# Int4 weights ahead of G, residual traffic on SyncE's queue, thresholds on GpSimd, output halves in sequence, in an 8-core two-layer block

## The chip, the cores and the metric

One Trainium2 chip, all 8 cores. Each core computes one of the 8 sequences (2048 rows of 1024), with all weights, and the cores exchange nothing. The metric is the device time in microseconds (us) of the slowest core. A profiled execution gives the span, the time from the first to the last instruction of one core.

## The reference, cut to what matters

Two layers, each with a normalisation and two branches added to the residual stream:

```
xn = layernorm(x)
x  = x + decayed_linear_attention(xn; Wq, Wk, Wv, Wo, Wd) * out_scale
       + xn @ int4(kernel) + bias + (xn @ a) @ b
xn = layernorm(x)
x  = x + alpha * (chunked decayed memory read(xn; W_write)) @ W_read.T
       + relu(xn @ tern(W1).T + b1) @ tern(W2).T + b2

int4(w) = clip(round(w / s), -8, 7) * s,  s = max|w| / 7
tern(W) = clip(round(W / (mean|W| + 1e-5)), -1, 1)
```

In the first layer row t attends to rows s > t: scores q.k, times the s-dependent decay to the power s-t-1. In the second the memory read, unrolled, is a sum over rows s < t with weight gamma^(t-s-1). The int4 scale needs the maximum over the whole matrix, the ternary thresholds the mean over each whole matrix, before a single element can be quantised.

## The kernel before

It is written engine by engine. `Queue.do` and `Queue.quiet` (L45, L51) append an instruction to the program of an engine, `Chan.dma` (L79) appends a DMA to the program of the engine that issues it, and `emit` (L55) writes each program out in that order: before an instruction, the waits for the semaphores that it depends on, on the same engine. So every engine, SyncE (`sp`) included, works strictly in the order of these calls, and nothing overtakes an instruction that waits.

Storage: XN is the normalised input, transposed; V the value rows; P the masked scores; XR holds four residual blocks of 128 rows (xr[0..3]); R[0..5] are six weight buffers of 16 KB a partition that are used again and again. PSUM is a ring of eight banks handed out by `take()` in program order; a bank is free once its evictor (`freed[b]`) is done.

Layer 0. Wv and Wo are multiplied into Wvo; 16 row blocks are normalised and transposed (`ln0_a` to `ln0_c`), and `vproj` makes V. Then G = Wq.T Wk / 32 (L457, 16 groups of 8 matmuls, evicted by ScalarE), the decay logits (`ldt`, L473 to L477, VectorE and ScalarE in turn), the int4 kernel (L480 to L501: four loads on SP, four maxima on VectorE, a cross-partition maximum on GpSimd, a round trip through DRAM to spread it over the partitions, two VectorE passes over each of four pieces), and `lora` (L505: a 16-row matmul whose bank is added to the int4 kernel, giving Wf). Then `gproj(0)` (8 groups) and the loop over four row tiles j of 512 rows: `scores0(j)` (a group for each column block i >= 4j, a mask made by VectorE and ScalarE, the product on VectorE), `gproj(j + 1)`, and four output blocks `out0(c)`.

`out0(c)` (L618) accumulates 8 matmuls with Wf and 16 - c with V for each half of 512 columns, alternating between the halves; VectorE adds both banks to xr (L647), `ln_stats` (L301) takes the statistics, ScalarE makes 1/std (L310, L311), VectorE normalises (L318), ScalarE (L657) and GpSimd (L658) make the residual x + xn + b2 that layer 1 needs, and GpSimd's queue stores it to res_d (L659). `resid_load(c + 4)` (L611) then loads the next x block into the same buffer on GpSimd's queue, and GpSimd adds the bias b0 (L614). `turn1` (L665) is the transpose on PE of an earlier block and its copy to XN.

Besides that, `stat_unit` (L536) is called 32 times: it loads 1 MB of W1 or W2 on SP into one of four slots (R[0], R[1], free only once the last `lora` has read the int4 kernel from them) and sums |w| on ScalarE (L551). Three calls stand after `gproj(0)`, one after every second score group of tiles 0 and 1, three after each output block of tile 0 and after block 4, by which all 32 are done. At tile 2 `thresholds` (L557) adds up, crosses partitions on GpSimd (L560), goes through DRAM and ends in three small VectorE operations (L563 to L565); W_write and W_read are loaded then. In tile 3 `quant(2)` follows each output block: a unit of quantisation is a 512 KB load on SP (L707), a compare on VectorE (L709) and a second pass (L715) that runs after the next unit's compare. Stage buffers are three pieces of P at first; from unit 9 on the four XR buffers join them, each once its last residual store has landed.

Layer 1. Wp = W_write.T W_read, V again, `quant(36)`, then for each tile `scores1`, 32 `ffn1` groups and four `out1` blocks; 21 more units are quantised after the first `ffn1` group. `scores1(0)` needs VectorE for its masks (L817), which stand in VectorE's program behind those 36 units.

## Time and profile before

| | us |
|---|---|
| median of 3 runs | 1145.24 (1144.12 to 1146.22) |
| the profiled execution, its own time | 1145.7 |
| its span, slowest core (core 4) | 1144.2 |
| spans of the other cores | 1127.9 to 1141.9 |
| PE busy | 1028.4 (90%) |
| VectorE, ScalarE, GpSimd busy | 377.8, 296.0, 114.9 |
| mean DMA rate | 113 GB/s |

Times below are in us from the start of the span, on core 4. A row of a timeline is: start, length, engine, line, operation, output <- input with its shapes, how often; in brackets how long the engine was idle before it and what released it. PE is the matmul unit, PEld its weight loads, DVE is VectorE, ACT ScalarE, POOL GpSimd, SP SyncE; a trailing q means the queue of the engine. PEclk is the clock granted to PE, 1.00 being 2.4 GHz and 0.50 being 1.2 GHz.

### The profile page before, as it was taken

The page shows a single profiled execution, that of the slowest core. Times are in us where ns is not written, and L with a number is a line of the kernel's source. Part 1 is how long each engine was busy: PE and PEld are TensorE (multiplying, and loading weights), DVE is VectorE, ACT ScalarE, POOL GpSimd, SP SyncE. Part 2 cuts the span into 40 slices and gives each one's busy share as a digit, 9 for nine tenths or more (in the row PEclk, how much of TensorE's full clock was granted, in tenths as well). Part 3 has the DMA queues.
Part 4 walks back from the last instruction along what each step waited for, and adds up shares of the span by engine and source line. Part 5 has one row for each costly group of instructions (what it writes and reads, how often), then busy time and mean ns, then how long its engine had stood idle before and what let it go on. Part 6 is the DMA issues. An engine that isn't in the chain of part 4 may idle for free.

```text
span 1144.2 us, 12846 instructions; the slowest of 8 cores (1127.9 to 1144.2 us)
## 1 busy us (share of the span) xinstructions
PE 1028.4 (90%) x4912; PEld 474.8 (41%) x4912; DVE 377.8 (33%) x568; ACT 296.0 (26%) x465; POOL 114.9 (10%) x100
## 2 busy tenths in 40 slices
PE   1599971999899868589999999999999999999998
PEld 0245430444444434234444444444444444444443
DVE  0289127232325325578999102000030000300000
ACT  0234320494673312133333100330003200033000
POOL 4000004001224531450000000000000000000000
PEclk9999995999899988879999999999999999999999
DMA  8986111793992258358777111001110012100000
GB/s 190 169 203 181 59 41 56 249 321 100 323 312 75 74 98 178 129 193 295 254 241 248 40 61 69 1 1 42 69 37 1 1 37 74 37 1 1 19 19 37
DMA packets 36699, 129.70 MB, mean 113 GB/s; under 512 B 3712, under 2 KB 4096, under 8 KB 34592
## 3 DMA queue, kind: packets, MB, share of 16 engines
q1 hardware_dynamic: 24304, 97.66, 26.0%
q0 software_dynamic: 11328, 29.43, 11.5%
q10 hardware_dynamic: 1008, 1.80, 0.6%
q8 instruction: 40, 0.66, 0.2%
q14 instruction: 19, 0.16, 0.0%
HBM read 124.75 MB, written 16.78 MB: 124 GB/s over the span
## 4 chain that ended last, share of the span: by engine, by line
PE 71%; DMA 16%; POOL 6%; DVE 3%; issue 2%; ACT 1%; DVEq 0%; POOLq 0%; ACTq 0%
PE pb L224 45%; PE pb L872 24%; DMA res_d<-XR 6%; DMA XR<-x 6%; DMA R<-WoT 3%; POOL XR L658 2%; POOL XR L614 2%; DMA col<-bnc 1%; PE pb L639 1%; PE pb L329 1%; POOL R L81 1%; DVE R L501 1%; DVE col L489 1%; DVE R L500 0%; DVE xnat L318 0%
## 5 line engine op out<-in xcount | busy, mean ns | idle before, releaser
L224 PE MATMUL pb<-XN,R 128*128 128x512 bf16 x1280 | 279.2, 381 | 0.0
L872 PE MATMUL pb<-R 128*128 128x512 fp8e4 x1024 | 223.6, 379 | 0.0
L837 ACT ACTIVATE R<-pb,smallS 128x512 bf16<-128x512 f32 x128 | 88.0, 687 | 391.4 <-PE pb L224 391.4
L224 PEld LDWEIGHTS pb<-XN,R 128*128 128x128 fp8e4 (+1 forms) x1280 | 125.4, 98 | 151.6 <-issue 2.7
L224 PE MATMUL pb<-R,XN 128*128 128x512 bf16 (+3 forms) x832 | 178.1, 375 | 0.4 <-ACT R L359 0.4
L879 DVE TENSOR_TENSOR XR<-pb,XR 128x512 f32<-128x512 f32 x32 | 20.6, 686 | 436.9 <-PE pb L872 436.9
L872 PEld LDWEIGHTS pb<-R 128*128 128x128 bf16 x1024 | 100.2, 98 | 120.8
L224 PEld LDWEIGHTS pb<-R,XN 128*128 128x128 bf16 x832 | 81.8, 101 | 89.6 <-issue 3.7
L224 PE MATMUL pb<-R 128*128 128x512 bf16 x320 | 75.7, 400 | 0.0
L329 PE MATMUL pb<-identS,xnat 128*128 128x128 bf16 x256 | 23.0, 243 | 48.6 <-DVE xnat L318 48.5
L551 ACT ACTIVATE R<-R 128x2048 f32<-128x2048 f32 x32 | 60.8, 1899 | 5.5 <-DMA R<-W2T 5.5
L639 PE MATMUL pb<-V,P 128*128 128x512 bf16 x272 | 61.3, 379 | 0.0
L872 PE MATMUL pb<-V,P 128*128 128x512 bf16 x272 | 61.3, 379 | 0.0
L639 PE MATMUL pb<-R,XN 128*128 128x512 bf16 x256 | 60.9, 393 | 0.0
L224 PE MATMUL pb<-XN 128*128 128x512 bf16 (+3 forms) x320 | 59.5, 347 | 0.0
L359 ACT CAST V<-pb 128x512 bf16<-128x512 f32 x64 | 37.4, 584 | 53.6 <-PE pb L224 53.5
L224 PEld LDWEIGHTS pb<-R 128*128 128x128 bf16 x320 | 32.7, 103 | 41.1 <-issue 7.6
L367 PE MATMUL pb<-R 128*128 128x512 bf16 x64 | 19.4, 457 | 30.2 <-DMA R<-WoT 30.2
L658 POOL TENSOR_TENSOR XR<-XR,b2r 128x1024 f32<-128x1024 f32 x16 | 38.5, 2407 | 77.1 <-ACT XR L657 77.0
L614 POOL TENSOR_TENSOR XR<-XR,R 128x1024 f32<-128x1024 f32 x16 | 38.0, 2377 | 73.5 <-DMA XR<-x 73.5
L590 DVE TENSOR_TENSOR P<-pb,R 128x512 bf16<-128x512 f32 (+3 forms) x40 | 24.5, 612 | 62.2 <-PE pb L224 26.2
L647 DVE TENSOR_TENSOR XR<-pb,XR 128x512 f32<-128x512 f32 x32 | 20.6, 686 | 71.5 <-PE pb L639 58.4
(88 smaller groups left out, 636.2 us busy)
## 6 DMA issues: line engine op xcount, KB each, us to landing
R<-W1T SPq DMA_DIRECT2D x16, 1024.0 KB, 8.3
R<-W2T SPq DMA_DIRECT2D x16, 1024.0 KB, 12.5
P<-W1T SPq DMA_DIRECT2D x18, 512.0 KB, 5.0
XR<-W2T SPq DMA_DIRECT2D x18, 512.0 KB, 4.7
XR<-x SPq DMA_DIRECT2D x16, 512.0 KB, 6.4
XR<-x POOLq DMA_DIRECT2D x16, 512.0 KB, 4.2
res_d<-XR POOLq DMA_DIRECT2D x16, 512.0 KB, 3.2
XR<-res_d SPq DMA_DIRECT2D x16, 512.0 KB, 3.3
```

What stands on the lines that cost most here:

```text
L224: t.matmul(o, lhs, rhs, start=f, stop=l))
L329: fn = (lambda p, dc=dc: p.transpose(pbB[b][:, dc * 128:(dc + 1) * 128], o[:, dc * 128:(dc + 1) * 128], ident[:, :]))
L359: t = act.do(lambda s: s.copy(o, pb[b][:, 0:n]), tok, *after)
L551: st_used[k] = act.do(lambda s: s.activation(st_slot[k], st_slot[k], AF.Abs, accum_out=wsum[:, u:u + 1]), t)
L590: t3 = dve.do(lambda v, i=i, b=b, m=m, n=n: v.tensor_tensor(P[:, i * 512:i * 512 + n], pb[b][:, 0:n], mask[m][:, 0:n], ALU.mult), tok, t2)
L614: xb_tok[c] = pool.do(lambda g: g.tensor_add(xr[c % 4], xr[c % 4], b0r), t, t_b0)
L639: t.matmul(pb[bs[hf]][:, :], lhs, rhs, start=f, stop=l))
L647: t = dve.do(lambda v, hf=hf: v.tensor_tensor(buf[:, hf * 512:hf * 512 + 512], pb[bs[hf]][:, :], buf[:, hf * 512:hf * 512 + 512], ALU.add) ...
L658: tp = pool.do(lambda g: g.tensor_add(buf, buf, b2r[:, :]), tr, t_b2)
L837: t = act.do(lambda s: s.activation(hid(fc), pb[b][:, :], AF.Relu, bias=small[:, S_B1 + fc:S_B1 + fc + 1]), tok)
L872: t.matmul(pb[bs[hf]][:, :], lhs, rhs, start=f, stop=l))
L879: t = dve.do(lambda v, hf=hf: v.tensor_tensor(buf[:, hf * 512:hf * 512 + 512], pb[bs[hf]][:, :], buf[:, hf * 512:hf * 512 + 512], ALU.add) ...
```

## The change

The decay logits and the int4 kernel are placed before G in every engine's program. `gproj(0)` calls a pair of `lora` matmuls after each of its groups. `resid_load` issues on SP and its bias add becomes a function of its own, `resid_bias`, called three blocks ahead instead of with the load; the store to res_d is issued on SP too. The three threshold operations run on GpSimd. In `out0` and `out1` all matmuls of half 0 come before those of half 1, and the first bn_stats waits for half 0 alone. `quant` is called with 1 instead of 2 in tile 3, and with 40 instead of 36 later.

```diff
--- before.py
+++ after.py
@@ -291,7 +291,6 @@
     xr = [XR[:, 1024 * k:1024 * k + 1024] for k in range(4)]
     xna = [xnat[:, 0:1024], xnat[:, 1024:2048]]
     ch_x = [chan(f"x{k}") for k in range(4)]
-    ch_xp = [chan(f"xp{k}") for k in range(4)]
     ch_rs = [chan(f"rs{k}") for k in range(4)]
     xr_free = [None] * 4
     nat_free = [()] * 2
@@ -303,8 +302,8 @@
         n = seq[0]
         seq[0] += 1
         a, b = n % 2, n % 3
-        ta = dve.do(lambda v: v.bn_stats(st[a][:, 0:6], buf[:, 0:512]), st_free[a], *after)
-        tb = dve.do(lambda v: v.bn_stats(st[a][:, 6:12], buf[:, 512:1024]))
+        ta = dve.do(lambda v: v.bn_stats(st[a][:, 0:6], buf[:, 0:512]), st_free[a], after[0])
+        tb = dve.do(lambda v: v.bn_stats(st[a][:, 6:12], buf[:, 512:1024]), after[-1])
         tc = dve.do(lambda v: v.bn_aggr(mv[b], st[a]), ta, tb)
         st_free[a] = tc
         td = act.do(lambda s: s.activation(lnv[b], mv[b][:, 1:2], AF.Ln, bias=c_eps), tc, t_cst)
@@ -454,22 +453,6 @@
         t_vp = vproj(c, Wvo, wvo_tok)
 
 
-    G = R[5]
-    g_tok = [None] * 16
-    t_gm = None
-    for dc in range(8):
-        for hf in range(2):
-            b = take()
-            t_gm = group(b, [(R[3][:, k * 1024 + dc * 128:k * 1024 + (dc + 1) * 128],
-                              R[4][:, k * 1024 + hf * 512:k * 1024 + hf * 512 + 512],
-                              t_q[k // 4], t_k[k // 4]) for k in range(8)])
-            g_tok[2 * dc + hf] = ev_act_scale(
-                G[:, dc * 1024 + hf * 512:dc * 1024 + hf * 512 + 512], b, 1.0 / 32.0, t_gm)
-
-
-    ch_t = [chan(f"t{k}") for k in range(3)]
-
-
     t1 = dve.do(lambda v: v.tensor_scalar(ldt, logit, small[:, S_IN:S_IN + 1], None, ALU.add), lgt[15])
     t1 = act.do(lambda s: s.activation(ldt, ldt, AF.Exp, scale=-1.0), t1)
     t1 = dve.do(lambda v: v.tensor_scalar_add(ldt, ldt, 1.0), t1)
@@ -482,9 +465,6 @@
     t_kn = []
     for k in range(4):
         t_kn.append(ch_kn[k].dma(sp, kqf[k], rows(kern, 2 * k, 2), t_vo2))
-    t_tab = ch_t[0].dma(sp, Rf[3][:, 1536:2560], tabF[:, 0:1024], t_gm)
-    t_ng = ch_t[1].dma(sp, NG, negT[:, 0:512], t_gm)
-    t_b0 = ch_t[2].dma(sp, b0r, bass.AP(b0_in.tensor, 0, [[0, 128], [1, D]]), t_gm)
     for k in range(4):
         t1 = dve.do(lambda v, k=k: v.reduce_max(wmx[:, k:k + 1], kqf[k], axis=AX.X,
                                                 apply_absolute_value=True), t_kn[k])
@@ -499,6 +479,25 @@
     for k in range(4):
         t1 = dve.do(lambda v, k=k: v.tensor_scalar(kqf[k], kqf[k], r0, MAGIC, ALU.mult, ALU.add), t_r0)
         t_kq.append(dve.do(lambda v, k=k: v.tensor_scalar(kqf[k], kqf[k], -MAGIC, s0, ALU.add, ALU.mult), t1))
+
+    G = R[5]
+    g_tok = [None] * 16
+    t_gm = None
+    for dc in range(8):
+        for hf in range(2):
+            b = take()
+            t_gm = group(b, [(R[3][:, k * 1024 + dc * 128:k * 1024 + (dc + 1) * 128],
+                              R[4][:, k * 1024 + hf * 512:k * 1024 + hf * 512 + 512],
+                              t_q[k // 4], t_k[k // 4]) for k in range(8)])
+            g_tok[2 * dc + hf] = ev_act_scale(
+                G[:, dc * 1024 + hf * 512:dc * 1024 + hf * 512 + 512], b, 1.0 / 32.0, t_gm)
+
+
+    ch_t = [chan(f"t{k}") for k in range(3)]
+
+    t_tab = ch_t[0].dma(sp, Rf[3][:, 1536:2560], tabF[:, 0:1024], t_gm)
+    t_ng = ch_t[1].dma(sp, NG, negT[:, 0:512], t_gm)
+    t_b0 = ch_t[2].dma(sp, b0r, bass.AP(b0_in.tensor, 0, [[0, 128], [1, D]]), t_gm)
     Wf = R[2]
     wf_tok = [None] * 16
 
@@ -516,7 +515,7 @@
 
     gt = [[None] * 8 for _ in range(2)]
 
-    def gproj(j):
+    def gproj(j, between=None):
         dst = g_sb[j % 2]
         for ec in range(8):
             b = take()
@@ -525,6 +524,8 @@
             prs[0] = prs[0] + tuple(xn_tok[4 * j:4 * j + 4])
             tok = group(b, prs)
             gt[j % 2][ec] = ev_act(dst[:, ec * 512:(ec + 1) * 512], b, tok)
+            if between is not None:
+                between(ec)
         return tok
 
 
@@ -560,9 +561,9 @@
         t1 = pool.do(lambda g: g.tensor_reduce(gsr[0:1, :], gs, axis=AX.C, op=ALU.add), tb)
         t1 = ch_bn.dma(pool, bnc[0:1, 2:4], gsr[0:1, :], t1)
         t1 = ch_bn.dma(pool, gsr, bass.AP(bnc.tensor, 2, [[0, 128], [1, 2]]), t1)
-        t1 = dve.do(lambda v: v.tensor_scalar(gsr, gsr, 1.0 / (DFF * D), EPS_BN, ALU.mult, ALU.add), t1)
-        dve.quiet(lambda v: v.tensor_scalar_mul(thr, gsr, 0.5), t1)
-        t_thr[0] = dve.do(lambda v: v.tensor_scalar_mul(nthr, gsr, -0.5))
+        t1 = pool.do(lambda g: g.tensor_scalar(gsr, gsr, 1.0 / (DFF * D), EPS_BN, ALU.mult, ALU.add), t1)
+        pool.quiet(lambda g: g.tensor_scalar(thr, gsr, 0.5, None, ALU.mult), t1)
+        t_thr[0] = pool.do(lambda g: g.tensor_scalar(nthr, gsr, -0.5, None, ALU.mult))
 
     mk_free = [None] * 3
     mk_n = [0]
@@ -606,12 +607,15 @@
 
 
     xb_tok = [None] * NCH
+    xl_tok = [None] * NCH
     res_tok = [None] * NCH
 
     def resid_load(c):
-        t = ch_xp[c % 4].dma(pool, xr[c % 4], bass.AP(x_in.tensor, c * 128 * D, [[D, 128], [1, D]]),
-                            xr_free[c % 4])
-        xb_tok[c] = pool.do(lambda g: g.tensor_add(xr[c % 4], xr[c % 4], b0r), t, t_b0)
+        xl_tok[c] = ch_x[c % 4].dma(sp, xr[c % 4], bass.AP(x_in.tensor, c * 128 * D, [[D, 128], [1, D]]),
+                                    xr_free[c % 4])
+
+    def resid_bias(c):
+        xb_tok[c] = pool.do(lambda g: g.tensor_add(xr[c % 4], xr[c % 4], b0r), xl_tok[c], t_b0)
 
     ln1_open = []
 
@@ -620,12 +624,11 @@
         m = c % 4
         n_s = NCH - c
         seqs = []
-        for d in range(8):
-            for hf in range(2):
+        for hf in range(2):
+            for d in range(8):
                 seqs.append((hf, xn(d, 128 * c, 128), Wf[:, d * 1024 + hf * 512:d * 1024 + hf * 512 + 512],
                              (wf_tok[2 * d + hf],)))
-        for i in range(c, NCH):
-            for hf in range(2):
+            for i in range(c, NCH):
                 seqs.append((hf, P[:, i * 512 + 128 * m:i * 512 + 128 * m + 128],
                              V[:, i * 1024 + hf * 512:i * 1024 + hf * 512 + 512], (p_tok[i], vtok[i][hf])))
         tot = 8 + n_s
@@ -649,14 +652,14 @@
                 toks[hf], xb_tok[c])
             freed[bs[hf]] = t
             te.append(t)
-        h = ln_stats(buf, *te)
+        h = ln_stats(buf, te[0], te[1])
         b = h[1]
         ta = dve.do(lambda v: v.tensor_scalar_add(r1[b], rs[b], 1.0), h[3])
         tb = dve.do(lambda v: v.tensor_scalar(nm[b], mv[b][:, 0:1], rs[b], -1.0, ALU.mult, ALU.mult))
         tn = ln_norm(h, buf)
         tr = act.do(lambda s: s.activation(buf, buf, AF.Identity, bias=nm[b], scale=r1[b]), tn, tb)
         tp = pool.do(lambda g: g.tensor_add(buf, buf, b2r[:, :]), tr, t_b2)
-        ts = ch_rs[c % 4].dma(pool, bass.AP(res_d.tensor, c * 128 * D, [[D, 128], [1, D]]), buf, tp)
+        ts = ch_rs[c % 4].dma(sp, bass.AP(res_d.tensor, c * 128 * D, [[D, 128], [1, D]]), buf, tp)
         xr_free[c % 4] = ts
         res_tok[c] = ts
         ln1_open.append((c, h, tn))
@@ -734,10 +737,13 @@
 
     for c in range(4):
         resid_load(c)
-    for dc in range(8):
-        for hf in range(2):
-            lora(dc, hf)
-    gproj(0)
+        resid_bias(c)
+
+    def lora_pair(dc):
+        lora(dc, 0)
+        lora(dc, 1)
+
+    gproj(0, lora_pair)
     for _ in range(3):
         stat_unit()
     t_st = None
@@ -772,11 +778,13 @@
                 turn1()
             if c + 4 < NCH:
                 resid_load(c + 4)
+            if c > 0 and c + 3 < NCH:
+                resid_bias(c + 3)
             if j < 2:
                 for _ in range(3):
                     stat_unit()
             if j == 3:
-                quant(2)
+                quant(1)
 
 
     for k in range(4):
@@ -798,7 +806,7 @@
 
     for c in range(NCH):
         t_vp1 = vproj(c, Wp, wp_tok)
-    quant(36)
+    quant(40)
 
     def slot(j, i):
         return i + 12 if j == 0 else i
@@ -852,13 +860,12 @@
         j, m = divmod(c, 4)
         bs = [take(), take()]
         seqs = []
-        for i in range(c + 1):
-            a = slot(j, i) * 512 + 128 * m
-            for hf in range(2):
+        for hf in range(2):
+            for i in range(c + 1):
+                a = slot(j, i) * 512 + 128 * m
                 seqs.append((hf, P[:, a:a + 128], V[:, i * 1024 + hf * 512:i * 1024 + hf * 512 + 512],
                              (p_tok[i], vtok[i][hf])))
-        for fc in range(NF):
-            for hf in range(2):
+            for fc in range(NF):
                 seqs.append((hf, hid(fc)[:, 128 * m:128 * m + 128], w2q(fc, hf * 512, 512),
                              (h_tok[fc], w2_tok[fc])))
         tot = c + 1 + NF
```

## Rows read from the trace of the kernel before

**Rows 1.** The page, chain that ended last: share of the span by engine.

```profile
PE 71%; DMA 16%; POOL 6%; DVE 3%; issue 2%; ACT 1%; DVEq 0%; POOLq 0%; ACTq 0%
```

**Rows 2.** PE's waits: line, releaser: us in total, times, longest.

```profile
PE pb L329 <- DVE xnat L318: 48.5, 9, 9.6
...
PE pb L507 <- DVE R L511: 32.1, 1, 32.1
```

**Rows 3.** Timeline of ScalarE: V eviction, Abs sums, score masks, evictions.

```profile
135.06 0.59 ACT L359 CAST V<-pb 128x512 bf16<-128x512 f32 x1 [1.14 <-PE pb L224]
...
217.54 1.91 ACT L551 ACTIVATE R<-R 128x2048 f32<-128x2048 f32 x1
...
250.77 2.97 ACT L359 CAST R<-pb 128x512 bf16<-128x512 f32 x6
...
311.52 0.29 ACT L586 ACTIVATE R<-R 128x128 f32<-128x128 f32 x1
...
334.46 3.98 ACT L359 CAST R<-pb 128x512 bf16<-128x512 f32 x8
```

**Rows 4.** Timeline of PE, 216 to 640 us.

```profile
216.80 0.55 PE L224 MATMUL pb<-R,XN 128*128 128x128 bf16 x7
...
375.67 1.01 PE L329 MATMUL pb<-identS,xnat 128*128 128x128 bf16 x8 [5.26 <-DVE xnat L318]
...
426.19 5.50 PE L639 MATMUL pb<-R,XN 128*128 128x512 bf16 x16
...
445.21 1.01 PE L329 MATMUL pb<-identS,xnat 128*128 128x128 bf16 x8 [3.99 <-DVE xnat L318]
...
474.57 1.01 PE L329 MATMUL pb<-identS,xnat 128*128 128x128 bf16 x8 [7.32 <-DVE xnat L318]
...
502.74 1.01 PE L329 MATMUL pb<-identS,xnat 128*128 128x128 bf16 x8 [3.98 <-DVE xnat L318]
...
584.58 55.42 PE L224 MATMUL pb<-XN,R 128*128 128x512 bf16 x256
```

**Rows 5.** Timeline of VectorE, 163 to 590 us.

```profile
163.50 0.18 DVE L475 TENSOR_SCALAR col<-col 128x16 f32<-128x16 f32 x1 [44.46 <-ACT col L474]
...
194.28 1.29 DVE L501 TENSOR_SCALAR R<-R,col 128x2048 f32<-128x2048 f32 x1
...
266.75 1.29 DVE L647 TENSOR_TENSOR XR<-pb,XR 128x512 f32<-128x512 f32 x2 [16.98 <-PE pb L639]
...
270.72 0.81 DVE L318 TENSOR_SCALAR xnat<-XR,col 128x1024 bf16<-128x1024 f32 x1
...
419.86 0.17 DVE L563 TENSOR_SCALAR col<-col 128x2 f32<-128x2 f32 x1 [30.27 <-DMA col<-bnc]
...
512.36 0.75 DVE L709 TENSOR_SCALAR A<-P,col 128x1024 fp8e4<-128x1024 f32 x1 [0.51 <-DMA P<-W1T]
...
587.98 1.68 DVE L817 TENSOR_TENSOR P<-pb,MS 128x512 bf16<-128x512 f32 x4
```

**Rows 6.** Timeline of SyncE's queue: the issues of stat loads.

```profile
205.46 69.72 SPq L81 DMA_DIRECT2D R<-W1T  x16
...
250.94 0.33 SPq L81 DMA_DIRECT2D R<-W1T  x1
```

**Rows 7.** Timeline of GpSimd, block 0's add and the load of block 4.

```profile
273.07 2.36 POOL L658 TENSOR_TENSOR XR<-XR,b2r 128x1024 f32<-128x1024 f32 x1 [67.94 <-ACT XR L657]
...
285.59 0.53 POOL L81 DMA_DIRECT2D XR<-x  x1 [9.02 <-DMA res_d<-XR]
```

**Rows 8.** Windows: busy PE, PEld, DVE, ACT, POOL; PEclk, DMA share, GB/s.

```profile
240.00:245.00 5.00, 5.00 (x25) 2.25 (x23) 1.38 (x2) 5.00 (x8) 0.00 (x0) 1.00 1.00 342
```

**Rows 9.** SyncE's waits: line, releaser: us in total, times, longest.

```profile
SPq L64 <- DMA out<-XR: 31.7, 13, 4.4
```

**Rows 10.** DMA issues of a stretch: count, KB each, median us to landing.

```profile
XR<-x POOLq DMA_DIRECT2D x1, 512.0 KB, 3.7
...
P<-W1T SPq DMA_DIRECT2D x12, 512.0 KB, 5.4
```

## The prediction

> **What bounds the kernel now.** I read the chain of waits first: it is 71% PE, but 16% DMA and 6% POOL [rows 1], so in places PE is not the limit. PE's own waits say where: 32.1 us in one piece for the int4 kernel (L511), 48.5 us in nine pieces for a normalised block (L318) [rows 2]. After 503 us PE never waits again. What can be won or lost lies before that.
>
> Stage A, the int4 kernel. V's last eviction is at 135.1 [rows 3]; G's 128 matmuls of 0.2165 us (256 took 55.42 [rows 4]) end at 162.6. The scores start at 216.8 [rows 4]. In between PE waits for VectorE, which itself sat 44.5 us for a ScalarE Exp that stood behind the sixteen G evictions, and then took from 163.5 to 195.6 for maxima, round trip and passes [rows 5].
>
> Stage B, row tiles 0 and 1. ScalarE works through 32 Abs sums of 1 MB each, in four slots. Their loads are alone in SP's program: sixteen from 205.46 on, the fifteenth at 250.94 [rows 6]. So before output block 0 normalises (270.7 [rows 5]), units 12 to 15 have been issued, though ScalarE uses unit 12 only after that. These loads run ahead of the work; the change is decided by whether they still can.
>
> Stage C, tiles 2 and 3. GpSimd's program does store, wait, load, wait, add, add for each block: it idles 9.0 us before the load at 285.6 [rows 7]. VectorE sits 30.3 us for the thresholds [rows 5]. PE waits 9.6 us at tile 2's start, then 7.3 and about 7 for blocks 13 and 14; from 474.57 to 502.74 it gets two blocks on, 14 us each [rows 2, 4].
>
> Stage D. VectorE quantises 64 units; it reaches the score masks at 587.98 [rows 5]. PE needs the banks that these free after the four ffn1 groups that start at 584.58 [rows 4], at 591.5. Slack 2.8 us.
>
> **The parts, costed,** against the profiled execution's own 1145.7 us (span 1144.2), 0.5 above the median of 1145.24.
>
> *1. Int4 ahead of G.* ScalarE's Exp now stands behind V's last eviction, at 135.7 [rows 3]. Maxima, round trip and passes take 32.1 us as before [rows 5] and end at 168, inside G and the first gproj groups. The lora matmuls sit between gproj groups: eight times (8+2) matmuls of 0.2165 are 17.3 us, so scores start at 180.0 instead of 216.8: **-36.8**. Part goes back at once. The stat loads wait for the last combined weight, now at 181.4; it used to come 12 us ahead of ScalarE's first Abs at 217.5 [rows 3, 6]. Three units at 3.07 us a MB (342 GB/s [rows 8]) and 2 us of latency end on ScalarE at 194.9, where they ended at 223.2: **-28.3**. From here ScalarE sets the pace as before [rows 3], so output block 0 starts at 223.0.
>
> *2. Residual rows and stores on SP.* SP takes its program in order and waits in order. After block c there now stands its store (waiting for GpSimd's add), then the load of block c+4 (waiting for that store to land), and only then, in tiles 0 and 1, three stat loads. They can't be issued ahead any more. ScalarE must run these Abs before the Ln of block c+1, for which VectorE's normalisation and PE's transposes wait. One cycle, from the start of a normalisation, N: GpSimd's add ends at N+4.7 [rows 5, 7]; SP stores at N+4.8 and is through the wait for the landing 2.7 later (0.3 of issue [rows 6], 31.7/13 of wait, as for the output stores [rows 9]): N+7.5. The residual load lands 3.7 later [rows 10], N+11.2; three MB at 3.07, N+20.4; the last Abs 2.1, N+22.5; Ln and Exp 1.0: next normalisation at **N+23.5**, against PE's 9.9 now. The bounds: a landing in a stretch with nothing beside it took 3.7, and here nothing competes, so I take that; three loads that shared the bandwidth would all land at N+20.4 and give N+28; with half the latencies hidden N+21.
> Block 0 ends at 233.4 and normalises at 237.0, block 3 at 307.5, and ScalarE is through its Abs at 330.0, where it was at 311.5 [rows 3]: already **+18.5**. Tile 1's scores take 22.9 as before (311.5 to 334.5 [rows 3]). Output block 4 starts at 353.5, ends at 362.1, normalises at 365.7; its three Abs give one more cycle, block 5 at 389.2. PE runs on from there without stat loads: block 7's transposes at 404.6 against 375.7 [rows 4], **+28.9**.
>
> *3. Tile 2: thresholds on GpSimd, no GpSimd chain.* From block 7's transposes to block 11's it was 69.5 us (375.67 to 445.21). Off go 9.6 of wait, 1.9 of slow restart behind it (16 matmuls took 5.50 at 426.19 [rows 4], where 16 at full pace take 3.6), 0.4 on transposes, 0.65 (part 6): 56.9. GpSimd's two adds (4.7 [rows 7]) and SP's 3.5 of store and wait lie under PE's 6 a block. Block 11's transposes: 461.5 against 445.2, **+16.3**. The three threshold operations (0.17 on VectorE [rows 5]) lie before GpSimd's next add: zero, at most 2.
>
> *4. Tile 3: the same block again.* One quantisation load stands behind each store on SP, and VectorE's compare, which waits for it, stands ahead of the next block's evictions. Store at N+4.8, load N+5.2, landing 5.4 [rows 10], compare 0.75 [rows 5], pass on the unit before 1.3, evictions 1.3 and bn_stats to normalisation 2.7 [rows 5]: a cycle of 16.7 (15.4 the first time), against 14. Block 12 normalises at 477.0, block 15 at 525.8, its transposes at 526.7 against 502.7 [rows 4]: **+24.0**. (Landing 4 to 7: a cycle of 15.3 to 18.3.)
>
> *5. Quantisation: four units fewer done.* 40 instead of 36 units then stand before the masks (8.2 us), and the next loads wait for block 15's store, so the first ones go through three slots with no head start: compares at N+11, 13, 17, 19, 24, the ninth of all at N+27. From that one to the masks it is 75.6 us (512.36 to 587.98 [rows 5]), plus 0.7 for the first mask: bank free at 629.1. PE wants it at 526.7+88.8 = 615.5. Stall **+13.6**, and **+1.9** for the slow restart as above. Bounds 0 and +20. W2's last unit follows 42 us later, PE comes to it 50 us later: covered.
>
> *6. Halves in sequence.* As many matmuls and weight loads. One eviction of two (1.29 the pair [rows 5]) leaves each block's latency, counted above, and the kernel's end: **-0.6**.
>
> Sum: 1145.7 + 24.0 + 13.6 + 1.9 - 0.6 = **1184.6, say 1185 us**, 3.4% slower.
>
> **Rivals.** *R1, faster, 1098.* The waits on SP hurt nobody: stat loads come in time, the cycle stays 9.9. Then -28.3 from part 1 stays, the waits of 9.6, 7.3 and 7.1 in tiles 2 and 3 go, 5.4 of quantisation comes (8.2 less 2.8): 1145.7-28.3-24.0-0.6+5.4. For it: four slots, and GpSimd's program is what the chain runs through between 275 and 500. Against: units 12 to 14 are used right after block 0 and would have to be issued before its store. It decides once a cycle falls under 16: five cycles times 7.8 are the whole 38.9. Chance 0.12. The Trainium skill speaks for it: DMA: Bandwidth & Descriptors, section Issuing engines are not separate DMA queues, says that DMAs of all issuers run on the same 16 engines and that who issues saves only the sequencer's issue time. By that alone part 2 would cost nothing and this rival's time would come out. The same page (Anatomy of one DMA) puts every semaphore wait on the issuing sequencer, and this trace agrees: GpSimd idle 9.0 us before it issues [rows 7].
> *R2, half-way, about 1155.* Latencies overlap, the cycle is near 19, and the stall of part 5 is 5: 1184.6 - 5x4.5 - 9 = 1153. Chance 0.13.
> *R3, slower still, about 1207.* The stat loads share the bandwidth, cycle 28: 5x4.5 more. Chance 0.13.
> *Forecast*, 1168 to 1200: 0.62.
>
> The range 1162 to 1212 holds the forecast, R3 and the upper side of R2; R1 is left out. About 0.2% is what a measurement of this kernel can tell from no change. Faster: R1 and a little of R2, 0.13; within it 0.02; slower 0.85.
>
> **What would show it.** Right: scores start near 180 and the 32.1 us are gone; the first stat load behind a store is issued 7.5 us after a normalisation, and this repeats every 23.5 us; ScalarE waits about 10 us on loads of R before each triple of Abs; PE's waits on L318 grow from 48.5 to over 80; in tile 3 VectorE waits about 10 us a block on loads of P; PE has a gap of 12 us near 615. Wrong: stat loads of tile 0 spaced 10 us; ffn1 starting with no gap; G's matmuls stretched by the passes beside them.

## The result and the profile after

| | before | after |
|---|---|---|
| median, us | 1144.68 (1142.99 to 1146.22, 4 runs) | 1203.94 (1195.51 to 1206.93, 4 runs) |
| ratio, 95% interval | | 1.0514 (1.0453 to 1.0575) |
| profiled execution, its own time | 1145.7 | 1195.5 |
| span of its slowest core | 1144.2 | 1194.0 (core 7) |
| PE busy, us | 1028.4 (90%) | 1035.8 (87%) |

The change makes the kernel 5.1% slower; 3.4% was forecast. The profiled execution is the fastest of the four, so the rows below add up to +49.8 us and not to the +59 of the medians. Some executions ran slower with a group of cores at a lower granted clock; a median holds them and a ratio does not, so where the two differ the ratio counts.

The page after: the chain that ended last, share of the span by engine, which answers to [rows 1].

```profile
PE 69%; DMA 12%; DVE 8%; issue 5%; POOL 2%; ACT 2%; SPq 1%; POOLq 0%; DVEq 0%; ACTq 0%
```

GpSimd's share fell from 6% to 2%, as the move of the DMAs promised, and nothing was won by it. PE's waits after, with those of ScalarE, VectorE and SyncE that lie behind them (line, releaser: us in total, times, longest):

```profile
SPq L64 <- POOL XR L661: 246.4, 15, 34.9
...
PE pb L328 <- DVE xnat L317: 84.2, 11, 19.7
...
ACT R L552 <- DMA R<-W2T: 43.7, 10, 15.4
...
ACT R L552 <- DMA R<-W1T: 36.3, 8, 12.8
...
DVE A8b L712 <- DMA P<-W1T: 23.7, 4, 10.9
...
PE pb L224 <- DVE P L591: 19.9, 2, 13.8
...
PE pb L224 <- DVE P L825: 12.9, 1, 12.9
...
PE pb L642 <- DVE P L591: 4.3, 2, 3.9
```

The 32.1 us for the int4 kernel [rows 2] are gone, and L317 (L318 before) has grown from 48.5 to 84.2. PE's waits on VectorE add up to 80.6 before and 121.3 after: +40.7. With 7.4 us more of busy PE that is 48.1 of the 49.8. The number of matmuls is the same; they took longer behind those waits, where the granted clock was lower (0.82 on average from 200.5 to 217.0, 0.75 from 336.9 to 349.0). The wait for WoT at the start of the kernel is 2.9 us longer as well (30.2 and 33.1). SP's first row says where to look: 246 us of waiting for GpSimd's residual add, with loads queued behind it.

SP's queue after, the issues of blocks 0 and 1 (start, length, operation):

```profile
184.27 30.27 SPq L81 DMA_DIRECT2D R<-W1T  x11
249.56 0.33 SPq L81 DMA_DIRECT2D res_d<-XR  x1
252.27 0.33 SPq L81 DMA_DIRECT2D XR<-x  x1
253.10 1.27 SPq L81 DMA_DIRECT2D R<-W1T  x3
...
275.23 0.85 SPq L81 DMA_DIRECT2D R<-W1T  x2
```

Before, fifteen stat loads had been issued by 250.94 [rows 6], without a wait for any store. Now eleven go ahead of block 0's store, and the next three stand behind it. ScalarE after: the first Abs of all, the first Abs of the triple behind block 0's store, the Ln (L309) that stands behind that triple, and the first Abs of the triple after it:

```profile
191.16 1.91 ACT L552 ACTIVATE R<-R 128x2048 f32<-128x2048 f32 x1 [7.99 <-DMA R<-W1T]
...
259.72 1.91 ACT L552 ACTIVATE R<-R 128x2048 f32<-128x2048 f32 x1 [12.80 <-DMA R<-W1T]
...
266.55 0.28 ACT L309 ACTIVATE col<-col 128x1 f32<-128x1 f32 x1
...
281.04 1.91 ACT L552 ACTIVATE R<-R 128x2048 f32<-128x2048 f32 x1 [11.48 <-DMA R<-W1T]
```

VectorE after: the normalisations of blocks 0 and 1; those of blocks 12 and 13 with the compare between them; that of block 15:

```profile
244.79 0.80 DVE L317 TENSOR_SCALAR xnat<-XR,col 128x1024 bf16<-128x1024 f32 x1
...
267.42 0.80 DVE L317 TENSOR_SCALAR xnat<-XR,col 128x1024 bf16<-128x1024 f32 x1
...
489.74 0.80 DVE L317 TENSOR_SCALAR xnat<-XR,col 128x1024 bf16<-128x1024 f32 x1
...
499.89 0.75 DVE L712 TENSOR_SCALAR A<-P,col 128x1024 fp8e4<-128x1024 f32 x1 [9.35 <-DMA P<-W1T]
...
504.33 0.81 DVE L317 TENSOR_SCALAR xnat<-XR,col 128x1024 bf16<-128x1024 f32 x1
...
537.39 0.81 DVE L317 TENSOR_SCALAR xnat<-XR,col 128x1024 bf16<-128x1024 f32 x1
```

A circle can be read off: normalisation 244.79, store 249.56, residual load 252.27, stat load 253.10, Abs 259.72, Ln 266.55, normalisation 267.42. It takes 22.6 us, where PE's own work for a block took 9.9.

PE after: the start of the scores, the start of block 0, the mask product in block 12, and the start of `ffn1`:

```profile
182.95 11.45 PE L224 MATMUL pb<-R,XN 128*128 128x128 bf16 x64
200.50 16.83 PE L224 MATMUL pb<-R,XN 128*128 128x512 bf16 x64 [6.09 <-DVE P L591]
...
230.98 1.89 PE L642 MATMUL pb<-R,XN 128*128 128x512 bf16 x8
...
481.81 0.38 PE L642 MATMUL pb<-V,P 128*128 128x512 bf16 x1 [3.85 <-DVE P L591]
...
640.22 49.97 PE L224 MATMUL pb<-XN,R 128*128 128x512 bf16 x224 [12.89 <-DVE P L825]
```

### The profile page after: what moved, and what is told of

The parts are those of the page before. It is cut to its first block, busy times and chain, and to the rows that moved or that the text cites. A ratio compares the mean times of both kernels' runs of the same rounds, so it can differ in the third digit from the quotient of the medians.

```text
span 1194.0 us, 12847 instructions; the slowest of 8 cores (1170.1 to 1194.0 us)
## 1 busy us (share of the span) xinstructions
PE 1035.8 (87%) x4912; PEld 475.9 (40%) x4912; DVE 376.6 (32%) x565; ACT 297.1 (25%) x465; POOL 94.9 (8%) x71
## 4 chain that ended last, share of the span: by engine, by line
PE 69%; DMA 12%; DVE 8%; issue 5%; POOL 2%; ACT 2%; SPq 1%; POOLq 0%; DVEq 0%; ACTq 0%
PE pb L224 40%; PE pb L879 23%; PE pb L642 5%; DVE R L718 4%; DMA R<-W2T 4%; DMA R<-WoT 3%; DMA P<-W1T 2%; DMA R<-W1T 2%; POOL XR L661 1%; DMA res_d<-XR 1%; PE pb L328 1%; ACT XR L660 1%; DVE xnat L317 1%; POOL R L81 1%; DVE R L584 1%
## 5 line engine op out<-in xcount | busy, mean ns | idle before, releaser
L224 PE MATMUL pb<-XN,R 128*128 128x512 bf16 x1280 | 280.4, 380 | 12.9 <-DVE P L825 12.9
L879 PE MATMUL pb<-R 128*128 128x512 fp8e4 x1024 | 226.2, 379 | 0.0
L224 PE MATMUL pb<-R,XN 128*128 128x512 bf16 (+3 forms) x832 | 183.7, 383 | 19.9 <-DVE P L591 19.9
L886 DVE TENSOR_TENSOR XR<-pb,XR 128x512 f32<-128x512 f32 x32 | 22.1, 692 | 432.4 <-PE pb L879 432.4
L328 PE MATMUL pb<-identS,xnat 128*128 128x128 bf16 x256 | 23.5, 247 | 84.2 <-DVE xnat L317 84.2
L642 PE MATMUL pb<-V,P 128*128 128x512 bf16 x272 | 65.3, 383 | 4.3 <-DVE P L591 4.3
L642 PE MATMUL pb<-R,XN 128*128 128x512 bf16 x256 | 65.6, 402 | 0.0
L879 PE MATMUL pb<-V,P 128*128 128x512 bf16 x272 | 63.9, 379 | 0.0
L328 PEld LDWEIGHTS pb<-identS,xnat 128*128 128x128 bf16 x256 | 19.2, 110 | 93.1 <-issue 89.3
L591 DVE TENSOR_TENSOR P<-pb,R 128x512 bf16<-128x512 f32 (+3 forms) x40 | 24.5, 612 | 71.4 <-ACT R L587 51.1
L366 PE MATMUL pb<-R 128*128 128x512 bf16 x64 | 18.0, 432 | 33.1 <-DMA R<-WoT 33.1
L650 DVE TENSOR_TENSOR XR<-pb,XR 128x512 f32<-128x512 f32 x32 | 21.5, 687 | 66.7 <-PE pb L642 66.7
```

The lines of the kernel that those rows point to most:

```text
L224: t.matmul(o, lhs, rhs, start=f, stop=l))
L328: fn = (lambda p, dc=dc: p.transpose(pbB[b][:, dc * 128:(dc + 1) * 128], o[:, dc * 128:(dc + 1) * 128], ident[:, :]))
L591: t3 = dve.do(lambda v, i=i, b=b, m=m, n=n: v.tensor_tensor(P[:, i * 512:i * 512 + n], pb[b][:, 0:n], mask[m][:, 0:n], ALU.mult), tok, t2)
L642: t.matmul(pb[bs[hf]][:, :], lhs, rhs, start=f, stop=l))
L650: t = dve.do(lambda v, hf=hf: v.tensor_tensor(buf[:, hf * 512:hf * 512 + 512], pb[bs[hf]][:, :], buf[:, hf * 512:hf * 512 + 512], ALU.add) ...
L879: t.matmul(pb[bs[hf]][:, :], lhs, rhs, start=f, stop=l))
```

## The experiments

The first theory is the prediction's: the int4 part gives 28 us, and SP's order takes it back and more, because a store that waits stands ahead of prefetch loads. The rival to each step stands in its expectation.

### One part alone

**int4_only** is the kernel before with the int4 part and the pairs of `lora` ahead of G.

```diff
-    for dc in range(8):
-        for hf in range(2):
-            lora(dc, hf)
-    gproj(0)
+    gproj(0, lora_pair)
```

> The kernel before with one part of the change alone: decay logits and int4 kernel ahead of G, lora pairs between the gproj groups. Theory T (part 2's waits on SP are what costs, part 1 gains): scores start near 183 as in the changed kernel, output block 0 about 25 us earlier than before, and nothing behind gives it back: 1145 - 25 = 1120 us, 1114 to 1127. Rival P (part 1 is itself a loser, because the stat loads lose their head start and PE restarts cold): 1145 or more.

Measured: median 1129.82, ratio 0.9752 (0.9716 to 0.9789); the span of the profiled core is 1115.3. So part 1 gives 28 us, which is its -28.3.

**resid_sp_only** is the kernel before with residual loads and stores on SP.

```diff
-        ts = ch_rs[c % 4].dma(pool, bass.AP(res_d...), buf, tp)
+        ts = ch_rs[c % 4].dma(sp, bass.AP(res_d...), buf, tp)
```

> The kernel before with another part alone: residual loads and stores in SP's program, bias add called three blocks ahead. Theory T: the step from block 0 to block 7's transposes grows by 25.3 + 35.5 = 60.8 us as in the changed kernel, tile 2 gives about 5 back (the threshold wait stays), tile 3 has two quantisation loads behind each store, cycle 20 instead of 14, +25: about 1230 us, 1215 to 1245. Rival W (it is not the order in SP's program but the shared transfers that cost; before too they shared the 16 engines): 1140 to 1155.

Measured: 1225.19 median, ratio 1.0691 (1.0659 to 1.0724). Its waits:

```profile
PE pb L328 <- DVE xnat L317: 100.0, 11, 20.7
...
DVE col L562 <- DMA col<-bnc: 10.7, 1, 10.7
```

The queue alone costs 79 us. The last row was not looked for: VectorE still does the thresholds here, and waits 10.7 us for them instead of 30.3 [rows 5]. A likely reason is that GpSimd, with no waits for stores in its program, gets to its part of the thresholds sooner. The two ratios multiply to 1.043; with the other parts on top it is 1.051.

### The same queue in another order

If order is the cause, the residual can stay on SP as long as the loads are issued ahead of the stores. **stat_ahead** issues stat loads three units before their use, **quant_ahead** issues quantisation loads as soon as a stage buffer is free (and quantises 2 and 36 units again); **both_ahead** does both.

```diff
+        while len(st_t) < min(u + 4, 32):
+            stat_load()
+        t = st_t[u]
...
-        t = ch_g[s].dma(sp, stage[s], src, stage_free[s])
+        t = q_ld[u]
```

> The changed kernel with the stat loads written three units earlier in SP's program (same loads, same slots, same sums, same residual traffic on SP). Theory T: ScalarE's waits on loads of R in tiles 0 and 1 (80 us in all) fall under 25, normalisations of tile 0 come 10 us apart, block 7's transposes come 50 to 60 us earlier: 1140 to 1155 us. Rival W: bytes and issuer are the same, so nothing moves, 1195 to 1205.

Measured: 1148.38, ratio 1.0011 (0.9989 to 1.0032). Against after's span of 1194.0 it is 1147.5. Its waits:

```profile
PE pb L328 <- DVE xnat L317: 48.9, 8, 13.5
...
ACT R L563 <- DMA R<-W2T: 18.0, 8, 4.8
```

The waits of ScalarE for loads of R fall from 80.0 to 34.6 (16.6 of it for W1T), not below the 25 expected: the order helps but doesn't free the queue, as SP shows:

```profile
255.62 0.33 SPq L81 DMA_DIRECT2D res_d<-XR  x1
264.57 0.33 SPq L81 DMA_DIRECT2D XR<-x  x1
```

Between block 1's store and the next load lie 9 us, where it was 2.7: SP waits for the landing of the store, which took 8.9 us. The stat loads are in flight beside it (the 16 DMA engines are 98% busy from 255 to 260, at 353 GB/s); that the sharing is what delays the store is an inference.

> The changed kernel with each quantisation load written into SP's program as soon as its stage buffer's last use stands in VectorE's program, and two units a block in tile 3 and 36 behind again. Theory T: VectorE's waits on loads of P (45 us) go, tile 3 from block 12's normalisation to block 15's falls from 48 us to about 30, and PE's wait of 12.9 us in ffn1(0) goes: 1204 - 30 = 1174 us, 1165 to 1182. If the shared port or the adds of GpSimd were the limit in tile 3: 1195 or more.

Measured: 1160.27, ratio 1.012 (1.0085 to 1.0156), below the expected range. Tile 3, from block 12's normalisation to block 15's, takes 29.4 us instead of 47.7, as expected. In the profile (span 1159.1) block 15 normalises at 519.40 against 537.39, 18 us earlier, and `ffn1` starts with no wait, 12.9 gone with its slow restart. These two are most of the 35 us between the spans.

> The changed kernel with the stat loads three units ahead and the quantisation loads as early as their buffer allows, residual traffic still on SP. Theory T: the two costs are separate and add up: 1145 with the first, 30 to 40 less with the second, less what overlaps: 1110 to 1125. If both cure the same wait: 1140 to 1148.

Measured: median 1190.12, ratio 0.974 (0.9718 to 0.9763), which is a time near 1113. In total it equals int4_only, but stage by stage it does not. Start of the normalisation of a block, in us:

| block | 0 | 4 | 8 | 12 | 15 |
|---|---|---|---|---|---|
| int4_only | 246.29 | 323.31 | 396.69 | 432.28 | 472.16 |
| both_ahead | 242.22 | 336.88 | 400.14 | 442.75 | 472.11 |

From block 0 to block 4 both_ahead loses 17.6 us: with the loads ahead, SP is still the worse place in tiles 0 and 1. From block 4 to block 8 it wins 10.1, and there VectorE no longer stands 29.9 us in a wait for the thresholds with the evictions behind it. It loses 7.0 to block 12 and wins 10.5 to block 15. So the equal totals do not show that the thresholds or the halves do nothing.

### The halves in sequence

In block 12 of after PE waits 3.85 us for a mask product of which half 0 needs the last column block early. **both_ahead_h0** lets `out0` alternate again.

```diff
-        for hf in range(2):
-            for d in range(8):
+        for d in range(8):
+            for hf in range(2):
```

> The same with out0's halves alternating again. Theory H (halves in sequence make block 12 want the last mask product after 11 matmuls instead of 21): PE's wait of 4 to 6 us on L591 in block 12 goes, each block's latency grows by 0.65, 16 blocks but few on the path: 3 to 5 us faster than with the halves in sequence. Rival: what PE doesn't wait there it waits on the next normalisation, no difference.

Measured: 1114.71, ratio 0.976 (0.9741 to 0.978). The wait of 3.9 on the product is gone and the waits on L328 are 42.5 instead of 34.3. Block 12 normalises 4.2 us earlier (438.56 against 442.75), but block 15 1.0 us later (473.14 against 472.11). So the theory that the sequence of halves costs something in the end fell, for the kernel with both kinds of load ahead. The kernel after was not run with alternating halves.

### The stat slots

In int4_only PE still stalls early in the scores, since the first stat load waits for the last `lora` of all. **int4_early** lets each of the first four slots go with its own last `lora`.

```diff
-        fr = st_used[k] if u >= 4 else wf_tok[15]
+        fr = st_used[k] if u >= 4 else wf_tok[4 * k + 3]
```

> Int4 alone, with each stat slot released by the last lora that reads its own quarter instead of by the last of all, so that the first stat loads are issued from 171 on instead of at 184. Theory T (in part 1 the gain is cut by the stat loads' lost head start): ScalarE's first Abs has no wait of 7 us, PE's 7.9 us wait on the mask product in tile 0 goes: 1117 - 8 = 1109 us. Rival: DMA rate sets the pace of the 32 units anyway, no difference from 1117.

Measured: 1107.37, ratio 0.9698 (0.9672 to 0.9723). PE's timeline of int4_early has no stall between the scores and block 0, which starts at 219.53 (the row with 16 matmuls), 12.5 us before int4_only's (232.03) and 11.5 before after's:

```profile
180.62 25.26 PE L224 MATMUL pb<-R,XN 128*128 128x128 bf16 x128
...
219.53 3.62 PE L644 MATMUL pb<-R,XN 128*128 128x512 bf16 x16
```

**both_early_h0** does the same to both_ahead_h0.

> both_ahead_h0 (residual on SP, both kinds of load issued ahead, output halves alternating, 2 and 36 units) with each of the first four stat slots freed by its own last lora instead of by the last lora of all. Theory (the first Abs waits for its load because the slots come free late; int4_early gained 10 us by it over int4_only): block 0 starts about 7 us earlier than in both_ahead_h0, and the time is 1115 - 8 = 1107 us (1103 to 1111). Rival (with the loads of three units ahead in SP's program ScalarE still waits for the waits of the stores, so an earlier start is lost again by tile 1): 1112 to 1116.

Measured: 1107.45, ratio 0.9697 (0.9675 to 0.972), as the theory had it. Blocks 0 and 1 normalise 7.6 us earlier, and the 8 us last to tile 3 (block 12 at 430.65 against 438.56).

### The residual back on GpSimd, and a miss

**resid_back** is after with only the residual back on GpSimd.

> The changed kernel with part 2 alone undone: residual loads and stores in GpSimd's program again, bias add right behind its load, everything else as changed. Theory T: SP holds only stat and quantisation loads, which run ahead as before; PE's waits on L318 fall from 84 to about 35, block 7's transposes come 25 us before those of the kernel before: 1117 (int4 alone) - 9 (thresholds) + 5 (four quantisation units more behind) = 1113 us, 1105 to 1120. If the losses came from int4, halves or the moved units: over 1150.

Measured: 1131.99, ratio 0.9909 (0.9885 to 0.9933), 19 us above the forecast. Tile 0 runs at its old pace. The loss is in tile 2, in GpSimd's timeline:

```profile
396.29 0.82 POOL L81 DMA_DIRECT2D R<-Ww  x1
...
399.09 0.76 POOL L81 DMA_DIRECT2D R<-WrT  x1
...
402.81 0.59 POOL L81 DMA_DIRECT2D res_d<-XR  x1 [0.58 <-POOL XR L662]
428.21 0.55 POOL L81 DMA_DIRECT2D XR<-x  x1 [24.82 <-DMA res_d<-XR]
```

Block 8's store lands 25 us after its issue, where others take 2.9: the four loads of W_write and W_read were issued just ahead of it (8 MB of fp32 in DRAM, cast on the way to 4 MB). Block 12's x is late, and PE waits 18.79 us. The kernel before has a stall like it: its block 8's store took 20.7 us, with the same loads issued 13 us ahead of it. Two runs moved those loads within GpSimd's program, behind block 8's residual (**resid_back_ww**) and behind block 11's (**resid_back_w11**).

```diff
             if c + 4 < NCH:
                 resid_load(c + 4)
                 resid_bias(c + 4)
+            if c == 8:                      # 11 in resid_back_w11
+                for k in range(2):
+                    t_ww.append(ch_ww[k].dma(pool, ...))
+                    t_wr.append(ch_wr[k].dma(pool, ...))
```

> The kernel after, with the residual loads and stores back on GpSimd's queue as in resid_back, and with the four loads of W_write and W_read issued behind block 8's store and block 12's load instead of ahead of them. Theory (in resid_back block 8's store sat 24.8 us behind these 4 MB on the same queue, so x for block 12 and the chain of tile 2 came late, PE's wait of 18.8 at L329): the wait of 24.8 is gone, PE's wait in tile 2 falls below 5 us, and the time is 1132 - 15 = 1117 us (1110 to 1122), ratio about 0.977. Rival (the 18.8 us come from GpSimd's own program, the threshold operations and the adds behind them, not from the queue): the wait of 18.8 stays and the time is 1128 to 1134.

Measured: 1126.58, ratio 0.9867 (0.9845 to 0.9889), a miss of 10 us. The stall did not go, it moved on with the weights. GpSimd:

```profile
390.42 0.60 POOL L81 DMA_DIRECT2D res_d<-XR  x1 [0.56 <-POOL XR L662]
393.98 0.54 POOL L81 DMA_DIRECT2D XR<-x  x1 [2.96 <-DMA res_d<-XR]
...
407.52 0.59 POOL L81 DMA_DIRECT2D res_d<-XR  x1 [0.57 <-POOL XR L662]
432.15 0.55 POOL L81 DMA_DIRECT2D XR<-x  x1 [24.04 <-DMA res_d<-XR]
```

Block 8's store now takes 3.0 us and block 9's takes 24.0, and PE's wait of 18.47 is at block 13's operand. That rules out GpSimd's program as the cause: the same program with the loads one block later has the same stall one block later.

> The kernel after with the residual on GpSimd's queue, as in resid_back_ww, but the four loads of W_write and W_read issued behind block 11's store and block 15's load, the last residual load that any block waits for. In resid_back_ww the wait of 24 us for a store did not go, it moved one block on with the weights (from block 8's store to block 9's), and PE's wait of 18.5 moved from block 12's operand to block 13's. Theory (the store lands only when the 4 MB issued just ahead of it on the queue are through): with the weights behind every residual load, GpSimd waits about 3 us for each store before block 12's, no PE wait at L329 is over 8 us, and the time is 1127 - 14 = 1113 us (1107 to 1118), less a little given back where the stores of blocks 12 to 15 hold up the stage buffers. Rival (GpSimd's program with store, load and two adds a block is the limit by itself in tiles 2 and 3): PE's waits in tile 3 stay above 20 us in sum and the time is 1121 to 1130.

Measured: 1132.29, ratio 0.9897 (0.9858 to 0.9936), a miss of 19 us in time, while the mechanism came out as stated: stores up to block 11's land in 2.9 to 4.6 us, and PE waits for no operand of a transpose longer than 5.1. But the weights come too late, and the price moved to Wp, in PE's timeline:

```profile
460.90 1.86 PE L224 MATMUL pb<-R 128*128 128x512 bf16 x4 [25.39 <-DMA R<-WrT]
472.76 10.66 PE L224 MATMUL pb<-R 128*128 128x512 bf16 x36 [10.00 <-DMA R<-WrT]
```

The expectation had not asked when Wp needs its operands. On this queue the weights cost a stall of 18 us before `out0` is done or 35 us behind it.

### Both queues, each where it is harmless

**hybrid** keeps the residual of blocks 0 to 4 on GpSimd, where stat loads fill SP's program, and puts it on SP from block 5 on, where the weights fill GpSimd's queue; quantisation loads ahead, slots freed early.

```diff
-        ts = ch_rs[c % 4].dma(sp, ...)
+        ts = (ch_rp if c < 5 else ch_rs)[c % 4].dma(pool if c < 5 else sp, ...)
```

> The kernel after with the residual loads and stores of blocks 0 to 4 on GpSimd's queue and from block 5 on SP's, where no stat load stands behind them; quantisation loads issued ahead of the stores, 2 and 36 units; each stat slot freed by its own last lora; thresholds on GpSimd. Theory (the cost of SP's queue lies in tiles 0 and 1 and in tile 3's loads alone, and from tile 2 on SP's queue is the better place for the residual because it is not behind the weights of 4 MB on GpSimd's): normalisations of tile 0 every 10 us as in int4_early, no PE wait over 5 us in tile 2, time 1107 - 12 = 1095 us (1090 to 1102), the fastest of all. Rival (GpSimd's queue costs nothing once the int4 part is early, so nothing is left to gain from SP's): 1105 to 1110, as int4_early.

Measured: 1086.97 (1084.44 to 1087.69), ratio 0.9516 (0.9495 to 0.9538), the fastest of all and 8 us below the forecast. PE's waits on VectorE in hybrid:

```profile
PE pb L330 <- DVE xnat L319: 25.9, 8, 5.1
...
PE pb L649 <- DVE P L593: 3.0, 2, 2.6
```

They fell from 80.6 us before to 28.9; with 9.1 us less of busy PE (1019.3) that is 60.8 of the 61.3 us between the spans of 1144.2 and 1082.9. Set beside both_early_h0, which has the same loads ahead and the same early slots but the residual on SP throughout, hybrid wins 19.4 us of its 20 before block 4 (311.17 against 330.52, from an equal start at 234.31 and 234.04): the residual of tiles 0 and 1 is better off on GpSimd even with the stat loads ahead. The two kernels also differ in the sequence of halves.

Set beside int4_early, hybrid wins in tiles 2 and 3: block 4 normalises at 311.17 against 313.87, block 8 at 375.00 against 389.26, block 15 at 443.72 against 462.88. The timeline of GpSimd in hybrid shows how tile 2 was won, otherwise than its expectation had put it:

```profile
363.48 0.21 POOL L568 TENSOR_SCALAR col<-col 128x2 f32<-128x2 f32 x1
363.79 0.82 POOL L81 DMA_DIRECT2D R<-Ww  x1
```

GpSimd has no store to wait for after block 4, so the thresholds end at 363.69, 11.3 us before block 8 normalises (375.00); in resid_back they ended at 396.19, 12 us behind it (384.29). The weights start as much earlier. The last of them still lands at 391.7, after the first store of tile 2 was issued at 379.72, and there the queue matters: on SP that store took 8.3 us (last section).

## Why the prediction was right, and where its sizes were off

The direction, the cause and the place were right: the time of 1203.94 lies in the range of 1162 to 1212. The forecast's centre was 19 us too low, 11 of them in the profiled execution (+49.8 against +38.9).

- *Part 1.* Alone it is worth 28 us, as int4_only shows. In the whole, scores start at 182.95 (forecast 180.0), and block 0 at 230.98, not 223.0. The term that was too good is "three units end on ScalarE at 194.9": the third ended at 199.8, 3.0 of it late start and 1.9 slower loads. PE, which had stalled 6.09 for the mask behind it, then ran 64 matmuls in 16.83 us where 13.9 is full pace. The slow restart, costed in parts 3 and 5, was left out here. Together that is the 8 us. The prediction's own figures do not fit one another here either: block 0 started at 256.27 before, so 28.3 us less is 228.0, and its 223.0 holds only if PE runs from the third sum on without a stall at full pace. By its own -28.3 the whole forecast would have been 5 us higher.
- *Part 2.* The store came 4.8 after the normalisation (4.8), the stat load 8.3 after it (7.5), and the loads landed 2.5 us apart (waits of 12.80, 0.48 and 0.43 before the three Abs), as the forecast had it and not as R3 did. Cycles were 22.6, 21.4 and 21.6 (23.5). ScalarE was through at 336.0, +24.5 against +18.5: 2.9 us behind at block 3's normalisation (310.44), and 3.1 more for its triple, whose first load was waited for 15.40. Block 4 started at 362.24 (353.5), another 2.7 us behind, since PE restarted slowly after 13.77 us of waiting for the masks (40 matmuls in 11.74 us, where 8.8 is full pace). With one shorter cycle (21.9) block 7's transposes came at 411.20 (404.6), +35.5 against +28.9. The Trainium skill's page DMA: Bandwidth & Descriptors (section Issuing engines are not separate DMA queues), by which the move costs nothing but saves issue time, says nothing of the order: resid_sp_only measured 79 us. Its section Anatomy of one DMA, by which waits sit on the issuing sequencer, is the one that this case bears out.
- *Part 3.* Block 11's transposes came at 468.83 (461.5): +23.6 remained of +35.5. With the chain of GpSimd's store, load and add gone, tile 2 gave back 11.9 us; 12.6 were forecast.
- *Part 4.* Cycles 14.6, 16.6 and 16.5 (15.4, 16.7), compares waiting 9.4 to 10.9 each. Block 15's transposes came at 538.34, +35.6 against +24.0. Tile 3 cost 12.0 where 7.7 were forecast: 5.4 more before block 12's normalisation, of which 4.3 are PE's waits for the mask products of half 0, less 1.1 by shorter cycles. That wait was missing in the forecast; VectorE's mask operations ran slower there (last section).
- *Part 5.* The stall is 12.89 us (13.6), with 36 units again it is none (quant_ahead).
- *Part 6.* -0.6 was forecast; both_ahead_h0 against both_ahead shows no difference.
- *The thresholds.* The three operations on GpSimd were costed at nothing, and take 0.2 us each. What they are worth depends on the residual. From block 4's normalisation to block 8's it is 73.4 us in int4_only and 63.1 in resid_back, both with the residual on GpSimd: 10.3 us by the thresholds on GpSimd (and the halves). With the residual on SP it is 76.4 in resid_sp_only and 73.9 in the kernel after: 2.5 us. In the kernel after, the two moves cure mostly the same wait, that of 30.3 us, which moving the residual alone cuts to 10.7.

R1 (faster, 1098) had stat loads in time and cycles of 9.9. That is what hybrid shows in tile 0, with cycles of 9.9, 9.9 and 10.3 and 1087 us; both_ahead has 9.9, 15.6 and 13.4 and 1113. In tiles 0 and 1 of the kernel after, its condition, a cycle under 16 us, was never met. R2 and R3 had cycles of 19 and 28; it was 22. That the time came out near R3's 1207 is not R3's mechanism: it is the start of block 0, the mask wait, and the 8.4 us between the profiled execution and the median, for which there is no row (in the other three executions two cores had a mean granted clock of 0.92 to 0.93).

## What to carry to other kernels

A DMA moved to another engine's queue also moves its waits: before moving it, list what stands behind it in the program there, and when that must be issued. Put a transfer that waits on a chain into the program where nothing behind it is urgent, stage by stage if need be, and issue prefetches before it. A small store that a chain waits for is held up by large loads in flight, most of all when they were issued ahead of it on its own queue (19 to 25 us here, against 7 to 8 on the other queue), so place the large ones between their earliest start and the time at which PE needs them.

## What the runs showed of the hardware

**A store during large loads.** A 512 KB store took 2.9 us on GpSimd's queue and 2.6 to 2.7 on SP's with nothing beside it. The loads of W_write and W_read are on GpSimd's queue in every kernel. The first store issued behind them, while they were in flight:

| kernel | four weight loads issued | last of them landed | store issued, queue | it took |
|---|---|---|---|---|
| before | 414.49 to 416.73 | 447.7 | 429.53, GpSimd | 20.7 |
| int4_only | 387.00 to 389.23 | 418.7 | 401.91, GpSimd | 19.4 |
| resid_back | 396.29 to 399.09 | 426.4 | 402.81, GpSimd | 24.8 |
| resid_back_ww | 401.17 to 403.81 | 430.3 | 407.52, GpSimd | 24.1 |
| after | 434.95 to 437.26 | 462.1 | 452.93, SP | 7.5 |
| both_ahead | 389.10 to 391.41 | 415.7 | 404.85, SP | 7.2 |
| hybrid | 363.79 to 366.10 | 391.7 | 379.72, SP | 8.3 |

On GpSimd's queue the store landed 1 to 3 us after the last of the weights, whether it was issued 4 or 13 us behind them; on SP's, issued 13 to 16 us behind them, it landed 2 to 4 us before the last of the weights. So the queue matters: at about the same distance 19 to 21 us against 7 to 8. About 5 us of that is that the weights themselves took 32 to 33 us from the first issue to the last landing in before and int4_only, and 27 to 28 in the three kernels with the store on SP; what else differed between them was not separated. A store on SP issued 4 us behind the weights was not tried. In resid_back_w11 PE got the last weights 28.9 us after their first issue (443.86 to 472.76).

**VectorE beside GpSimd's adds.** The mask operation of VectorE after, grouped by shape (us in total, mean ns); before, the mean is 742 ns:

```profile
L584 DVE SCALAR_TENSOR_TENSOR R<-R,col 128x512 f32<-128x512 f32 x4 | 5.0, 1256 | 0.0
```

Only one of these four is slow, at 2.79. It is the last of the four operations ahead of block 12, of 128, 256, 384 and 512 columns, which took 1.83, 1.18, 1.67 and 2.79 us where 0.34, 0.48, 0.61 and 0.74 are their means before. GpSimd's adds ran from 465.80 to 475.74 and from 477.26 to 479.60, and the slow operations lie on them. The int4 passes of the kernel before show the same. VectorE's, a long one and a short one behind it:

```profile
182.73 3.17 DVE L501 TENSOR_SCALAR R<-R,col 128x2048 f32<-128x2048 f32 x1
185.83 1.27 DVE L500 TENSOR_SCALAR R<-R,col 128x2048 f32<-128x2048 f32 x1
```

GpSimd's add in the same stretch:

```profile
182.17 2.66 POOL L614 TENSOR_TENSOR XR<-XR,R 128x1024 f32<-128x1024 f32 x1 [4.86 <-DMA XR<-x]
```

The long pass lies on the add, the short one behind it; a second pass of 3.17 at 189.80 lies on the add at 189.36. In the kernel after, with GpSimd idle there, all eight take 1.28 or 1.29. The Trainium skill's page GPSIMD Engine Reference (section 1. Specifications) says that the two engines share their way into SBUF and get in each other's way for some instructions of VectorE, and the rows agree. No run varied the adds by themselves, so it is no tested cause; in block 12 it cost PE 4.3 us.

**A third clock.** In stat_ahead the granted clock of the profiled core stood at 0.81, neither of the two levels, from 490 to about 635 us (columns as in [rows 8]):

```profile
490.00:500.00 10.00, 9.91 (x38) 4.13 (x38) 6.76 (x8) 2.95 (x5) 0.00 (x0) 0.81 0.46 140
...
640.00:650.00 10.00, 10.00 (x48) 4.58 (x47) 0.00 (x0) 2.06 (x3) 0.00 (x0) 1.00 0.01 2
```

38 matmuls went through in 10 us, and 48 afterwards. Core 5 shows the same; of the other two cores of that die core 6 has 1.00 from 490 on and core 7 from 500 on; core 7 has a span of 1146.1 against 1147.5, so the comparison doesn't hang on it. The Trainium skill's page TensorE: Matmul & The Clock Gate (section Seeing it yourself) states a limiter at 13/16 that takes a whole die: the level agrees, the whole die does not.
